# A decoder layer: the projections of the second attention in three one-pass products of high and low parts

## The chip, the cores and the metric

The kernel runs on one core of one Trainium2 chip. The metric is the device time of one execution in microseconds (us), the median of several runs. Engines are called as in the profile: PE is TensorE (its weight loads are PEld), DVE is VectorE, ACT is ScalarE, POOL is GpSimd, and SP is SyncE, which here only issues DMAs (SPq).

## What is computed

x and the context are 8 batches of 256 rows of 256 numbers. Three blocks follow each other, each on layer-normed rows and added to x:

```
x = x + retention(ln(x))                         # q k^T with a decay, no softmax
q = ln(x) @ wq + bq;  k = ctx @ wk + bk;  v = ctx @ wv + bv
x = x + softmax(causal(q k^T) / 16) v @ wo + bo  # 16 heads of 16
x = x + top-1 mixture of 16 experts (256 -> 1024 -> 256), capacity 160 rows
```

The change touches the second line: the three products with wq, wk and wv.

## The kernel before

Each engine has its own instruction list, and semaphores order them. The batches go in four pairs p = 0..3 of 512 rows.

**First part, `retention(p)`.** For p = 0..3 the first attention is made, with a stage of `retention` on each engine. Its own projections (`fold` L1205, `values1` L1216) already use high and low parts: ACT copies the turned rows from PSUM as the high part, DVE subtracts it from PSUM to get the low part (L888), and PE makes three one-pass fp32r products, `PASSES = ((0,0),(1,0),(0,1))`. POOL adds both parts to `xT` (L510), takes the power for the reciprocal deviations (`norm1`, `norm2`: L475, L476), permutes wq and wk by heads once in `retention(0)` (L521), and adds bias rows (L496). DVE waits for `norm2(p-1)` before `apply2` (L847), which makes the normed rows `xn2` of the second attention.

**Second attention's inputs, `project(p, i)`.** Ten pieces a pair. Pieces 0 and 1 turn the normed rows into `xT`, 2 and 3 turn the context rows `cx` into `cT` (L1292, copied by ACT). Pieces 4 and 5 make q, 6 and 7 make k: two fp32 products of 512 columns each (L1296). Pieces 8 and 9 make v: four fp32 products of 256 columns each (L1302). After each of the pieces 4 to 7, ACT writes the first bf16 part (L684), DVE the rest into `qk` (L917), ACT the middle part, and DVE the last part (`split`, L924). SP then stacks these parts into `qst` and `kst` with six DMAs a piece (`stack_parts`, L380 and L385). DVE adds bv into `va` (L935).

Pair 0 is projected inside the first part, at `p == FIRST_PROJECTED` (2), all ten pieces one after the other in two PSUM banks. Pairs 1 to 3 are projected in the step loop.

**Step loop, T.** One step of T is one unit of scores: batch T // 12, twelve units a batch. PE makes scores for the row maxima (L1320 to L1327), DVE takes the maxima (L946, L950), and 15 steps later the shifted scores (L1357, L1361), exponentials (ACT L697), selection (POOL L532) and the weighted sum (L1382) follow, and later the output projection and gate in `visit(b, v)`. The pieces of pair p stand at fixed steps of the 24 steps before it is used:

```python
PIECES = (0, 2, 4, 6, 8, 10, 13, 15, 18, 20)
STACKS = (13, 14, 15, 17)
```

So pair 1 is projected in T = 0..20, pair 2 in 24..44, pair 3 in 48..68. Three PSUM banks hold the scores; `scores` waits for the maxima three units back. The context rows of pair p + 1 are loaded by SP once piece 3 of pair p is made (L369).

**Last part.** Sixteen experts, bound by PE, untouched by the change.

Of the kernel before, what the change touches and what calls it, by code (L numbers as in the profile page):

```python
# [25 lines left out]
P = 128  # L26
# [41 lines left out]
def decoder_layer(nc, x, ctx_in, wq1, wk1, wv1, theta, wq, bq, wk, bk, wv, bv, wo, bo,  # L68
# [6 lines left out]
    with ExitStack() as stack:  # L75
# [21 lines left out]
        wq_s = sb("wq_s", [P, KD, D])  # L97
        wk_s = sb("wk_s", [P, KD, D])
        wv_s = sb("wv_s", [P, KD, D])
        wo_s = sb("wo_s", [P, KD, D])  # L100

        wq_p = sb("wq_p", [P, KD, G, DH, HG])
        wk_p = sb("wk_p", [P, KD, G, DH, HG])
# [3 lines left out]
        gw_c = sb("gw_c", [E, D])  # L107
# [35 lines left out]
        pr = cut([2, 3 * P])  # L143
        again(0)
# [22 lines left out]
        wv1_s = cut([KD, D])  # L167
        again(0)
# [32 lines left out]
        with ExitStack() as attention:  # L201

            def at(name, shape, dt=F32):
                return attention.enter_context(nc.sbuf_tensor(name, shape, dt))
            xT = at("xT", [P, KD, PT])
            cT = at("cT", [P, KD, PT])
# [3 lines left out]
            cx = at("cx", [P, TPP, D])  # L210
            with ExitStack() as early:


                def pair_of_parts(name, width):
                    return tuple(early.enter_context(nc.sbuf_tensor(f"{name}_{part}", [P, KD, width], F32R))[:]
                                 for part in ("high", "low"))
                xT_parts = pair_of_parts("xT", PT)
# [51 lines left out]
        rest_ok, mid_ok = sem("rest_ok"), sem("mid_ok")  # L269

# [36 lines left out]
        def _(sp):  # L307
# [17 lines left out]
            sp.dma_start(cx[:], ctx_v[:, 0:TPP, :]).then_inc(c_in[0], 16)  # L325
# [77 lines left out]
            project(0, 4)  # L403
# [6 lines left out]
            for T in STEPS:  # L410
                for b, v in visits_at(T, SP_VISITS):
                    visit(b, v)
                if turned_at(T) is not None:
                    max_rows(turned_at(T))
                if piece_at(T):
                    project(*piece_at(T))
                if split_at(T, STACKS):
                    stack_parts(*split_at(T, STACKS))
# [36 lines left out]
        def _(pool):  # L455
# [49 lines left out]

            def retention(p):
# [5 lines left out]
                if p + 1 < PAIRS:  # L512
                    norm1(p + 1)
                if p >= 1:
                    norm2(p - 1)
                if p == 0:
                    pool.wait_ge(wb_in, 16 * 6)
                    for w_to, w_of in ((wq_p, wq_s), (wk_p, wk_s)):
                        for k in range(KD):
                            for g in range(G):  # L520
                                pool.tensor_copy(w_to[:, k, g], w_of[:, k, g * P:(g + 1) * P].rearrange(  # L521
                                    "p (h d) -> p d h", h=HG)).then_inc(perm_ok, 1)
# [106 lines left out]
        def _(act):  # L629
# [39 lines left out]
            def project(p, i):  # L669
# [4 lines left out]
                if i < 4:  # L674
                    dst = (xT, cT)[i // 2][:, i % 2, :]
# [129 lines left out]
        def _(dve):  # L805
# [133 lines left out]

            def maxima(b, u, j):  # L940
# [152 lines left out]
            for T in STEPS:  # L1093
# [72 lines left out]
        def _(pe):  # L1166
# [106 lines left out]
            def project(p, i):  # L1273
# [4 lines left out]
                elif i >= 2:  # L1278
                    pe.wait_ge(pj_act, i - 1)
                    if i >= 6:  # L1280
                        pe.wait_ge(rest_ok, i - 5)
                if i in (4, 6):
                    pe.wait_ge(pj_act, 8 * p + i - 2)
# [9 lines left out]
                elif i < 8:  # L1293
                    which, g = (i - 4) // 2, i % 2
                    for k in range(KD):
                        last = pe.matmul(piece_bank(p, i), (wq_p, wk_p)[which][:, k, g].rearrange("p d h -> p (d h)"),  # L1296
                                         (xT, cT)[which][:, k, :], start=(k == 0), stop=(k == KD - 1))
                else:
                    for j in range(2):
                        t = 2 * (i - 8) + j  # L1300
                        for k in range(KD):
                            last = pe.matmul(piece_bank(p, i)[:, j * D:(j + 1) * D], cT[:, k, t * P:(t + 1) * P],  # L1302
                                             wv_s[:, k, :], start=(k == 0), stop=(k == KD - 1), skip_group_check=True)
# [215 lines left out]
            for p in range(PAIRS):  # L1519
# [12 lines left out]
                if p == FIRST_PROJECTED:  # L1532
                    pe.wait_ge(perm_ok, 2 * KD * G)
# [213 lines left out]
```

## Time and profile before

| | |
|---|---|
| median of 3 runs | 410.61 us (409.7 to 411.62) |
| profiled execution, own time | 412.82 us |
| its span | 411.1 us |
| PE busy | 373.1 us (91%) |
| DVE busy | 272.5 us (66%) |
| ACT busy | 179.1 us (44%) |
| POOL busy | 141.7 us (34%) |

Busy times are unions of the instructions' spans. The experts' part starts near 275 us and ends with the span; the first part ends near 73 us, and the step loop lies between.

### The profile page before, as it was taken

How to read it: one execution, taken by the hardware profiler on the slowest of the kernel's cores; microseconds unless marked ns; L12 is line 12 of the kernel's file. 1: busy time of each engine (PE TensorE's matmuls, PEld its weight loads, DVE VectorE, ACT ScalarE, POOL GpSimd, SP SyncE). 2: the span in 40 equal slices, each digit the busy share in tenths (PEclk: the TensorE clock that was granted, in tenths of full speed). 3: DMA queues.
4: the chain of work that ended last, by engine and by line, in shares of the span. 5: the costliest groups of instructions: out<-in, count | busy, mean ns of one | idle time of the engine just before them, and what ended most of it. 6: DMA issues, size and time to landing. Idle time of an engine off the chain costs nothing.

```text
span 411.1 us, 8803 instructions
## 1 busy us (share of the span) xinstructions
PE 373.1 (91%) x3362; PEld 308.5 (75%) x3362; DVE 272.5 (66%) x688; ACT 179.1 (44%) x355; POOL 141.7 (34%) x256
## 2 busy tenths in 40 slices
PE   8898999978799989998898887889899999999993
PEld 7787858745565667567676565789889989989991
DVE  3769866888557878678878525756557746665650
ACT  3221342234465638565655655134435334533430
POOL 4585503024233656435457452701110111011101
PEclk9999999999899999999999989999999999999998
DMA  7984057366410570047101006159999979887000
GB/s 227 352 220 113 4 160 195 73 245 178 128 51 3 159 204 31 27 125 227 44 28 53 30 23 231 64 174 383 370 343 325 310 246 316 294 296 234 27 11 6
DMA packets 61023, 67.10 MB, mean 163 GB/s; under 512 B 13237, under 2 KB 55799, under 8 KB 60981
## 3 DMA queue, kind: packets, MB, share of 16 engines
q1 hardware_dynamic: 58372, 62.19, 48.4%
q0 software_dynamic: 1728, 3.85, 2.7%
q8 instruction: 27, 0.44, 0.4%
q10 hardware_dynamic: 880, 0.50, 0.4%
q14 instruction: 16, 0.12, 0.1%
HBM read 43.04 MB, written 9.51 MB: 128 GB/s over the span
## 4 chain that ended last, share of the span: by engine, by line
PE 61%; DVE 15%; DMA 8%; SPq 6%; issue 4%; POOL 3%; ACT 2%; ACTq 0%; POOLq 0%; DVEq 0%
PE bank L1569 14%; PE bank L1296 6%; PE bank L1587 6%; DMA region_q<-slots 5%; PE bank L1382 4%; PE bank L1602 4%; PE bank L1591 3%; DVE mx L950 3%; PE bank L1440 2%; PE bank L1361 2%; PE bank L1302 2%; DMA bo_s<-in_L_xattn_bo_dram 2%; PE bank L1320 2%; DVE parts L924 2%; PE bank L1428 1%
## 5 line engine op out<-in xcount | busy, mean ns | idle before, releaser
L532 POOL TENSOR_SCALAR_AFFINE_SELECT pT<-pT 128x256 f32<-128x256 f32 (+1 forms) x96 | 46.4, 492 | 50.5 <-ACT pT L697 49.5
L697 ACT ACTIVATE pT<-bank 128x512 f32<-128x512 f32 x96 | 55.3, 597 | 18.2 <-PE bank L1361 9.9
L612 POOL DMA_INDIRECT out_dram<-region_q x20 | 19.5, 974 | 118.9 <-DVE region_q L1128 105.6
L791 ACT ACTIVATE hT_high<-bank 128x384 fp32r<-128x384 f32 (+1 forms) x48 | 21.9, 456 | 68.1 <-PE bank L1569 68.1
L950 DVE TENSOR_REDUCE mx<-bank 128x2 f32<-128x512 f32 x64 | 42.3, 682 | 1.5 <-PE bank L1327 1.2
L1150 DVE SCALAR_TENSOR_TENSOR hT_low<-bank,hT_high 128x384 fp32r<-128x384 f32 (+1 forms) x48 | 24.6, 512 | 27.8 <-ACT hT_high L791 27.7
L1569 PE MATMUL bank<-xdT,region_k 128*128 128x160 f32 x256 | 36.1, 299 | 0.0
L1569 PEld LDWEIGHTS bank<-xdT,region_k 128*128 128x128 f32 x256 | 35.1, 190 | 0.0
L1587 PE MATMUL bank<-w_high,hT_high 128*128 128x256 f32 x128 | 34.1, 293 | 0.0
L1587 PE MATMUL bank<-w_low,hT_high 128*128 128x256 f32 x128 | 32.7, 283 | 0.0
L638 ACT ACTIVATE oT<-bank 128x256 f32<-128x256 f32 (+1 forms) x41 | 17.1, 417 | 32.2 <-PE bank L1382 30.8
L1382 PE MATMUL bank<-pT,region_v 128*32 128x128 f32 (+1 forms) x512 | 28.4, 341 | 0.1
L946 DVE TENSOR_REDUCE mx<-bank 128x4 f32<-128x512 f32 x32 | 21.8, 680 | 7.8 <-PE bank L1320 7.8
L1361 PE MATMUL bank<-region_q,region_k 98*128 98x256 bf16 x128 | 24.9, 279 | 1.2 <-ACT pT L697 1.2
L1587 PEld LDWEIGHTS bank<-w_low,hT_high 128*128 128x128 f32 x128 | 24.5, 192 | 0.0
L1587 PEld LDWEIGHTS bank<-w_high,hT_high 128*128 128x128 f32 x128 | 24.4, 191 | 0.0
L1591 PE MATMUL bank<-w_high,hT_low 128*128 128x256 f32 x128 | 23.1, 283 | 0.0
L1382 PEld LDWEIGHTS bank<-pT,region_v 128*32 128x32 f32 x512 | 13.6, 111 | 12.0 <-issue 5.5
L1325 PE MATMUL bank<-region_k,region_q 96*128 96x128 bf16 x128 | 22.0, 223 | 0.1
L1327 PE MATMUL bank<-region_k,region_q 128*128 128x128 bf16 x128 | 21.9, 222 | 0.0
L568 POOL DMA_INDIRECT slots<-rec,slot_u x16 | 16.9, 1059 | 13.6 <-DMA region_q<-slots 8.0
L984 DVE TENSOR_TENSOR w_low<-region_k,w_high 128x1024 fp32r<-128x1024 f32 x12 | 14.2, 1221 | 8.1 <-ACT w_high L638 8.1
(211 smaller groups left out, 933.6 us busy)
## 6 DMA issues: line engine op xcount, KB each, us to landing
region_k<-in_L_ffn_w_dram SPq DMA_DIRECT2D x14, 1024.0 KB, 7.6
region_w<-in_L_ffn_w_dram SPq DMA_DIRECT2D x7, 1024.0 KB, 7.5
region_v<-in_L_ffn_w_dram SPq DMA_DIRECT2D x7, 1024.0 KB, 6.2
region_q<-parts SPq DMA_DIRECT2D x48, 128.0 KB
region_k<-parts SPq DMA_DIRECT2D x48, 128.0 KB
region_q<-in_L_ffn_w_dram SPq DMA_DIRECT2D x4, 1024.0 KB, 10.1
slots<-blank SPq DMA_DIRECT2D x1, 2600.0 KB, 15.3
region_q<-slots SPq DMA_DIRECT2D x20, 130.0 KB, 3.9
```

The costliest lines, as they stand in the source:

```text
L532: pool.affine_select(out=view, in_=view, compare_op=ALU.is_ge, fill=0.0, base=0, pattern=[[0, heads], [1, P]], channel_multiplier=-1).then ...
L697: act.activation(pT[:, n % 6, :], bank[2 + n % 2], ACT.Exp, scale=1.0 / D ** 0.5).then_inc(exp_ok, 1)
L791: act.activation(hT_parts[0][:, f, :], hidden_rows[:, :, 0:P], ACT.Relu).then_inc(h_high_ok, 1)
L950: dve.tensor_reduce(mx[:, b % 2, 1, h:h + 2], SCORE_BANK[n % 3].rearrange("p (h k) -> p h k", h=2), AX, ALU.max).then_inc(s_max, 1)
L1150: dve.scalar_tensor_tensor(out=hT_parts[1][:, f, :], in0=hidden_rows[:, :, 0:P], scalar=0.0, in1=hT_parts[0][:, f, :].bitcast(F32), op0=AL ...
L1296: last = pe.matmul(piece_bank(p, i), (wq_p, wk_p)[which][:, k, g].rearrange("p d h -> p (d h)"), (xT, cT)[which][:, k, :], start=(k == 0), ...
L1325: pe.matmul(dst[:, i * S:i * S + P], qst[0:KS, p % 2, h, o + P:o + S], kst[0:KS, p % 2, h, o:o + P], start=True, stop=True)
L1361: last = pe.matmul(dst[:, i * S:(i + 1) * S], kst[0:KM, p % 2, h, o:o + P], qst[0:KM, p % 2, h, o:o + S], start=True, stop=True)
L1382: last = pe.matmul(dst, lhs, rhs, start=(kt_ == 0), stop=(kt_ == 1), skip_group_check=True)
L1569: last = pe.matmul(bank[1 + f // 3][:, (f % 3) * CAP:(f % 3 + 1) * CAP], w1_s[e % WR][:, k, f * P:(f + 1) * P], xdT[:, k, e % (2 * J), :], ...
L1587: pe.matmul(dst, hT_parts[0][:, f, :], w2_parts[part][:, e % 2, f, :], start=(f == 0 and part == 0), stop=False)
L1591: last = pe.matmul(dst, hT_parts[1][:, f, :], w2_parts[0][:, e % 2, f, :], start=False, stop=(f == FT - 1))
```

## The change

- wq, wk and wv are kept as fp32r high and low parts. The raw weights move into the region of the first expert's weights. In `retention(0)` POOL's eight permuting copies now write the high parts. A new POOL function `weights_low`, in `retention(1)` between `norm1(2)` and `norm2(0)`, copies wv whole and makes the low parts: eight subtractions of 128x128 in the heads' order and one of 128x512.
- ACT's copies of pieces 0 to 3 write high parts. A new DVE function `low_rows(p, i)` subtracts them from the PSUM bank (four a pair, 128x512). In the step loop it stands one step behind its piece. PE waits for it before it writes the bank again and before pieces 4 and 6.
- Each fp32 product of pieces 4 to 9 becomes three one-pass products.
- The context rows `cx` share the buffer `qk`, so SP loads those of pair p + 1 only after the last `stack_parts` of pair p.
- `gw_c` and `xT` move to other places in memory.

```diff
@@ POOL
+            by_heads = [(which, k, g, w_of[:, k, g * P:(g + 1) * P].rearrange("p (h d) -> p d h", h=HG))
+                        for which, w_of in enumerate((wq_s, wk_s)) for k in range(KD) for g in range(G)]
+
+            def weights_low():
+                pool.tensor_copy(wv_parts[0], wv_s[:]).then_inc(perm_ok, 1)
+                for n, (which, k, g, of) in enumerate(by_heads):
+                    pool.wait_ge(perm_ok, n + 1)
+                    pool.tensor_tensor(wqk_parts[which][1][:, k, g], of,
+                                       wqk_parts[which][0][:, k, g].bitcast(F32), ALU.subtract).then_inc(w_low_ok, 1)
+                pool.wait_ge(perm_ok, 2 * KD * G + 1)
+                pool.tensor_tensor(wv_parts[1], wv_s[:], wv_parts[0].bitcast(F32), ALU.subtract).then_inc(w_low_ok, 1)
...
                 if p + 1 < PAIRS:
                     norm1(p + 1)
+                if p == 1:
+                    weights_low()
                 if p >= 1:
                     norm2(p - 1)
@@ DVE
+            def low_rows(p, i):
+                dve.wait_ge(pj_act, 8 * p + i + 1)
+                parts_T = (rows_T, ctx_T)[i // 2]
+                dve.tensor_tensor(parts_T[1][:, i % 2, :], piece_bank(p, i), parts_T[0][:, i % 2, :].bitcast(F32),
+                                  ALU.subtract).then_inc(rows_low, 1)
...
                 if p == FIRST_PROJECTED:
                     for i in range(10):
+                        if i < 4:
+                            low_rows(0, i)
...
+                if piece_at(T - 1) and piece_at(T - 1)[1] < 4:
+                    low_rows(*piece_at(T - 1))
                 if rows_at(T):
                     apply2(*rows_at(T))
@@ PE
+                if 1 <= i <= 4:
+                    pe.wait_ge(rows_low, 4 * p + i)
...
                     pe.wait_ge(pj_act, i - 1)
+                    pe.wait_ge(rows_low, min(i - 1, 4))
...
                 if i in (4, 6):
-                    pe.wait_ge(pj_act, 8 * p + i - 2)
+                    pe.wait_ge(rows_low, 4 * p + i - 2)
...
                     for k in range(KD):
-                        last = pe.matmul(piece_bank(p, i), (wq_p, wk_p)[which][:, k, g].rearrange("p d h -> p (d h)"),
-                                         (xT, cT)[which][:, k, :], start=(k == 0), stop=(k == KD - 1))
+                        for a, b in PASSES:
+                            last = pe.matmul(piece_bank(p, i), wqk_parts[which][a][:, k, g].rearrange("p d h -> p (d h)"),
+                                             (rows_T, ctx_T)[which][b][:, k, :], start=(k == 0 and a == b),
+                                             stop=(k == KD - 1 and b == 1))
@@ SP
-            def project(p, i):
-                if i == 4 and p + 1 < PAIRS:
-                    sp.wait_ge(pj_pe, 10 * p + 4)
-                    sp.dma_start(cx[:], ctx_v[:, TPP * (p + 1):TPP * (p + 2), :]).then_inc(c_in[p + 1], 16)
...
+                if n == 2 * G - 1 and p + 1 < PAIRS:
+                    sp.dma_start(cx, ctx_v[:, TPP * (p + 1):TPP * (p + 2), :]).then_inc(c_in[p + 1], 16)
```

The pieces 8 and 9 change as the pieces 4 to 7 do.

## Rows read from the trace of the kernel before

**Rows 1.** The page: shares of the chain that ended last, by engine.

```profile
PE 61%; DVE 15%; DMA 8%; SPq 6%; issue 4%; POOL 3%; ACT 2%; ACTq 0%; POOLq 0%; DVEq 0%
```

**Rows 2.** Busy time by stretch: PE, PEld, DVE, ACT, POOL, then clock and DMA.

```profile
73.00:110.00 37.00, 29.33 (x262) 20.75 (x260) 28.64 (x58) 13.03 (x23) 8.78 (x15) 1.00 0.59 172
110.00:154.00 44.00, 41.22 (x407) 29.56 (x405) 32.33 (x74) 25.33 (x51) 19.34 (x36) 0.96 0.34 98
```

**Rows 3.** Timeline of PE, both kinds of product: start, duration, line, count.

```profile
14.10 0.40 PE L1212 MATMUL bank<-xT_high,gram_low 128*128 128x512 f32 x1
...
16.43 0.39 PE L1212 MATMUL bank<-xT_low,gram_high 128*128 128x512 f32 x1
16.65 0.28 PE L1222 MATMUL bank<-wv_high,xT_high 128*128 128x256 f32 x1
...
18.92 0.28 PE L1222 MATMUL bank<-wv_high,xT_low 128*128 128x256 f32 x1
...
50.14 3.70 PE L1296 MATMUL bank<-xT,wq_p 128*128 128x512 f32 x8 [0.20 <-ACT cT L638]
...
57.35 3.72 PE L1302 MATMUL bank<-wv_s,cT 128*128 128x256 f32 x16
```

**Rows 4.** Timeline of POOL up to 40 us.

```profile
10.04 1.27 POOL L504 TENSOR_TENSOR wv_low<-region_w,wv_high 128x512 fp32r<-128x512 f32 x1 [2.08 <-ACT wv_high L638]
...
19.27 1.49 POOL L521 COPY wq_p<-wq_s 128x128 f32<-128x128 f32 x4 [2.23 <-DMA bo_s<-in_L_xattn_bo_dram]
...
29.84 1.04 POOL L476 TENSOR_TENSOR rstd<-vare,mhalf 128x4 f32<-128x4 f32 x1
34.18 0.23 POOL L475 TENSOR_SCALAR vare<-mv 128x4 f32<-128x4 f32 x1 [3.31 <-DVE mv L839]
...
36.27 2.92 POOL L496 TENSOR_TENSOR xs<-xs,bo_s 128x256 f32<-128x256 f32 x4 [0.73 <-DVE xn L847]
```

**Rows 5.** The chain that ended last, 30 to 42 us.

```profile
30.91 1.38 DVE region_q L829 x4
...
35.80 2.11 DVE xn L847 x4
37.92 1.21 DVE xT_low L888 x2
...
39.17 3.01 PE bank L1212 x12
```

**Rows 6.** Timeline of DVE and ACT while pair 0 is projected.

```profile
48.57 2.20 DVE L847 TENSOR_SCALAR xn<-xs,mv,rstd 128x256 f32<-128x256 f32 x4
...
52.16 0.69 ACT L684 ACTIVATE parts<-bank,cols 128x512 bf16<-128x512 f32 x1 [1.59 <-PE bank L1296]
```

**Rows 7.** SP's queue: pair 0's last stack DMAs; context loads, us to landing.

```profile
68.31 1.89 SPq L385 DMA_DIRECT2D region_k<-parts  x3
...
cx<-in_ctx_dram SPq DMA_DIRECT2D x4, 512.0 KB, 5.9
```

**Rows 8.** The chain that ended last in steps 2 to 11: first and last maximum.

```profile
77.47 0.69 DVE mx L950
...
86.88 0.61 DVE mx L950
```

**Rows 9.** PE's two longest waits of the first 120 us, and the clock behind the second.

```profile
13.76 0.50 PE L1212 MATMUL bank<-xT_high,gram_high 128*128 128x512 f32 x1 [1.57 <-DVE xT_low L888]
...
109.82 0.40 PE L1320 MATMUL bank<-region_k,region_q 128*128 128x128 bf16 x4 [2.24 <-DMA region_k<-parts]
...
109.80:115.00 5.20, 5.18 (x53) 4.05 (x54) 2.11 (x4) 3.20 (x6) 1.45 (x3) 0.67 0.02 5
```

**Rows 10.** Timeline of pair 2's projection: DVE before piece 4, PE at pieces 4 and 9.

```profile
119.51 0.42 DVE L994 TENSOR_TENSOR o_n<-bank,rden 128x256 f32<-128x256 f32 x1
...
119.47 1.88 PE L1296 MATMUL bank<-xT,wq_p 128*128 128x512 f32 x4
...
145.38 1.99 PE L1302 MATMUL bank<-wv_s,cT 128*128 128x256 f32 x8 [1.14 <-DVE region_v L935]
```

More of the change, by code:

```diff
@@ L95, in decoder_layer, with weight_parts @@
         ones_b = sb("ones_b", [P, P], BF16)
-        wq_s = sb("wq_s", [P, KD, D])
-        wk_s = sb("wk_s", [P, KD, D])
-        wv_s = sb("wv_s", [P, KD, D])
         wo_s = sb("wo_s", [P, KD, D])
-        wq_p = sb("wq_p", [P, KD, G, DH, HG])
-        wk_p = sb("wk_p", [P, KD, G, DH, HG])
+        def weight_parts(name, shape):
+            return tuple(stack.enter_context(nc.sbuf_tensor(f"{name}_{part}", shape, F32R))[:]
+                         for part in ("high", "low"))
+        wqk_parts = (weight_parts("wq", [P, KD, G, DH, HG]), weight_parts("wk", [P, KD, G, DH, HG]))
+        wv_parts = weight_parts("wv", [P, KD, D])
         gw_s = sb("gw_s", [E, D])
@@ L106, in decoder_layer @@
         gw_mv = sb("gw_mv", [E, 2])
-        gw_c = sb("gw_c", [E, D])
         gwT = sb("gwT", [P, KD, E])
@@ L143, in decoder_layer @@
         pr = cut([2, 3 * P])
+        gw_c = cut([D], rows=E)
         again(0)
@@ L167, in decoder_layer @@
         wv1_s = cut([KD, D])
+        wq_s, wk_s, wv_s = cut([KD, D]), cut([KD, D]), cut([KD, D])
         again(0)
@@ L204, in at, with in_parts @@
                 return attention.enter_context(nc.sbuf_tensor(name, shape, dt))
-            xT = at("xT", [P, KD, PT])
-            cT = at("cT", [P, KD, PT])
+            def in_parts(name):
+                return tuple(attention.enter_context(nc.sbuf_tensor(f"{name}_{part}", [P, KD, PT], F32R))[:]
+                             for part in ("high", "low"))
+            rows_T, ctx_T = in_parts("rows"), in_parts("ctx")
             qk = at("qk", [P, G, PT])
@@ L209, in decoder_layer @@
             xs = at("xs", [P, NT, D])
-            cx = at("cx", [P, TPP, D])
+            cx = qk[:].rearrange("p g t -> p (g t)").rearrange("p (t d) -> p t d", d=D)
             with ExitStack() as early:
@@ L216, in pair_of_parts @@
                                  for part in ("high", "low"))
+                xT = early.enter_context(nc.sbuf_tensor("xT", [P, KD, PT], F32))
                 xT_parts = pair_of_parts("xT", PT)
@@ L269, in decoder_layer @@
         rest_ok, mid_ok = sem("rest_ok"), sem("mid_ok")
+        rows_low, w_low_ok = sem("rows_low"), sem("w_low_ok")
         s_pe, s_max, m_pe, m_ok = sem("s_pe"), sem("s_max"), sem("m_pe"), sem("m_ok")
@@ L401, in visit @@
                                  ).then_inc(row_out[b % 2], 16)
-            project(0, 4)
             for n in range(2 * G):
@@ L517, in retention @@
                     pool.wait_ge(wb_in, 16 * 6)
[L518 to L522, printed above, removed]
+                    for which, k, g, of in by_heads:
+                        pool.tensor_copy(wqk_parts[which][0][:, k, g], of).then_inc(perm_ok, 1)
                 if 1 <= p <= 2:
@@ L674, in project @@
                 if i < 4:
-                    dst = (xT, cT)[i // 2][:, i % 2, :]
+                    dst = (rows_T, ctx_T)[i // 2][0][:, i % 2, :]
                     copy(dst, piece_bank(p, i)).then_inc(pj_act, 1)
@@ L1301, in project @@
                         for k in range(KD):
-                            last = pe.matmul(piece_bank(p, i)[:, j * D:(j + 1) * D], cT[:, k, t * P:(t + 1) * P],
-                                             wv_s[:, k, :], start=(k == 0), stop=(k == KD - 1), skip_group_check=True)
+                            for a, b in PASSES:
+                                last = pe.matmul(piece_bank(p, i)[:, j * D:(j + 1) * D],
+                                                 ctx_T[a][:, k, t * P:(t + 1) * P], wv_parts[b][:, k, :],
+                                                 start=(k == 0 and a == b), stop=(k == KD - 1 and b == 1),
+                                                 skip_group_check=True)
                 last.then_inc(pj_pe, 1)
@@ L1532, in _ @@
                 if p == FIRST_PROJECTED:
-                    pe.wait_ge(perm_ok, 2 * KD * G)
+                    pe.wait_ge(w_low_ok, 2 * KD * G + 1)
                     pe.wait_ge(x1_ok, TPP * FIRST_PROJECTED)
```

4 lines of the change are left out of this document (1 added, 3 removed).

## The prediction

> **What bounds the kernel now.** I read the page first, then the stretches, the chain that ended last in order of time, and the timelines of each engine where that chain passes the edited lines. The page gives PE 61% of the chain and DVE 15% [rows 1], but what PE time is worth differs by stage. In the first part the chain goes DVE, PE, DVE: at 35.8 us it stands on `apply2`, then on DVE's low parts of the first attention, and only then on PE's `fold` [rows 5]. In steps 2 to 11 it stands on DVE's maxima, back to back, since no exponentials run yet: DVE is busy 28.64 of 37 us there and PE waits for it [rows 2, 8]. Steps 13 to 23 hang on SP: 24 stack DMAs, after which PE waits 2.24 us for the last to land [rows 9]. From T = 24 on PE is busy 41.22 of 44 us and is the bound, with DVE busy 32.33 [rows 2]. The same holds for pair 3. The sum below is made against the profiled execution (own time 412.82 us, span 411.1); that time is 2.2 us above the median of 410.61, to which I add the sum.
>
> **Products.** A one-pass product of 512 columns follows the one before at (16.43 - 14.10)/10 = 0.233 us, one of 256 columns at (18.92 - 16.65)/19 = 0.119 us. The fp32 product appears as two records: 3.70 us less the last one's tail for 8 records of 512 columns is 0.45 a record with its load, so 0.86 to 0.90 a product; 16 records of 256 columns take 3.6, so 0.45 a product [rows 3]. Three passes cost 0.70 against 0.87 and 0.36 against 0.44. A pair has eight of each: 8 x 0.17 + 8 x 0.08 = 2.0 us less on PE, 8 us over four pairs. This counts only where PE is the bound.
>
> **POOL's new work.** `weights_low` stands between `norm1(2)`, which ends at 30.88, and `norm2(0)`, which now starts at 34.18 [rows 4]. It issues ten instructions. The subtraction of 128x512 is 1.27 us. For one of 128x128 I go on the line through 0.73 (128x256, L496) and 1.27 (128x512): 0.46, eight are 3.7; the permuting copy of the same tile, 0.37, is the bound below and 0.73 the bound above [rows 4]. The contiguous copy of wv lies between one 128x128 copy (0.4) and four (1.5); I take 1.2, as the bytes are those of the four. The sum is 6.2 us (4.7 to 8.6), so `norm2(0)` starts at 37.1 and everything behind it is 2.9 us late (1.4 to 5.1). Queued behind it: `apply2(0)` on DVE (35.80), behind that DVE's L888, and PE's `fold(2)` waits for that [rows 5]. DVE has no idle time from there to the end of `apply2(1)`, so nothing takes it back: **+2.9**.
>
> POOL then runs beside DVE's `apply1(2)`. Where L847 and POOL's L496 overlap, four tiles on DVE take 2.20 us, and POOL's tile stays at 0.73 [rows 4, 6]. I charge nothing, since DVE waits for POOL afterwards anyway. The Trainium skill (SBUF — State Buffer, Who interferes with whom) says that a VectorE instruction in a 2-port mode and a GpSimd instruction block each other whole, whichever starts second; by it the sum would be higher by the DVE tiles that POOL waits for. As a mechanism of this kernel that is a rival below.
>
> **Pair 0's projection.** PE now needs the low rows. `low_rows(0, 0)` stands behind `apply2(1)`, which ends at 50.77 [rows 6]; one costs 0.61 (1.21 for two) [rows 5]. In the old clock: low rows 0 and 1 at 51.4 and 52.0, piece 2 turned at 51.4 to 51.9 and copied by ACT (0.6) to 52.6, low rows 2 at 53.3, 3 at 53.9; piece 4 (waits for low rows 3 of 4) starts at 53.4, against 50.14 before. Then pieces 4 to 7 at 1.4 each, if DVE and ACT keep up (ACT's part is 0.69 [rows 6], DVE's about the same, then the bank is free: about 0.2 lost), and 8 and 9 at 1.45: end at 62.3 against 61.0. DVE's last `va` ends 1.8 late, for which `retain(2)` waits. SP begins to stack 2.7 later, and its 24 DMAs, which now end at 70.2 [rows 7], have some slack inside, so they end at 72.4, +2.2; T = 0 waits for them. Both give **+2.0** (bounds 1.2 and 3).
>
> **The clock.** A PE wait of 1.57 us left the granted clock at its full level (2.4 GHz); behind the one of 2.24 us the clock was at 0.67 over 5.2 us, that is at the 1.2 GHz level for most of it, and 0.33 x 5.2 = 1.7 us were lost [rows 9]. The change makes two larger gaps: `fold(2)` waits from 38.7 to 42.1 (3.4 us), and PE does 1 us of work between 48.5 and 53.4. Each may cost up to 1.7 us. I count one of them, **+1.7** (0 to 3.2).
>
> **Pair 1, T = 0 to 11.** DVE is the bound [rows 8], and gets four low rows of 0.61 and a wait of 0.3 for ACT at the first: **+2.8** (2.2 to 3.2). PE's saving there is hidden. The stack's SP chain starts behind it and is of the same length, so T = 24 is as late. The new load of `cx` (512 KB) is issued at about 72.8 old clock for pair 1 and has to land before piece 2 at T = 4, about 80.5 with the shifts; a context load takes 5.9 us [rows 7], so it is hidden by about 1.8; without that cover T = 4 would wait. For pair 2 it stands ahead of the maxima rows of batch 1 on SP's queue, which are needed at T = 27: 0.5 us of issue, hidden by three steps. Moving `xT` and `gw_c` costs nothing: their readers are done before the new neighbours are written.
>
> **Pairs 2 and 3.** PE-bound. Low rows 0 to 2 fall where DVE has idle time. Low rows 3 stands behind `visit(b, 0)`, whose L994 ends at 119.9, and piece 4 started at 119.5 to 119.6 [rows 10]: it now waits until 120.5, +0.9. Against that pieces 4 to 7 save 4 x 0.33. Piece 8 lies beside a DVE chain and saves nothing; piece 9, which PE waits for DVE to begin [rows 10], saves 0.3. Sum -0.8 a pair, **-1.6** (0 to -4 for both; -4 is the whole of PE's 2 us a pair).
>
> **Sum.** 2.9 + 2.0 + 1.7 + 2.8 - 1.6 = +7.8. I round to +7.5, since SP's and DVE's waits partly cover each other. That is 418.1 by the median and 420.3 for the profiled execution.
>
> **Rivals.**
> - PE pays in full: POOL's and DVE's work is hidden, and four pairs save 2.0 each, 402.6. For it speaks PE's 91%; against it the chain, which names DVE and POOL at just the edited places. It decides if `weights_low` takes under 3.3 us (then `norm2(0)` isn't late) and the maxima in T = 2 to 11 aren't back to back. For POOL that is under half of my sum. Chance 0.08.
> - The delays cover each other and the clock stays up: POOL 1.4, pair 0 1.2, pair 1 2.2, pairs 2 and 3 -4: +0.8, 411.4, no change that shows. Chance 0.12.
> - Only the clock stays up, or POOL is faster: +4 to +6, 415. Chance 0.22.
> - Both gaps drop the clock: 7.8 + 1.5 = +9.3, 419.9. Chance 0.12.
> - POOL waits for each of the four DVE tiles of `apply1(2)` (1.38 us in all [rows 5]), which run while `weights_low` begins: +1.4 on all the above, 419.5. In the rows POOL's tile beside L847 is no longer than elsewhere, against it. Chance 0.08.
> - The late `cx` load lands behind the stack traffic at over 8 us and T = 4 waits: +2 more, 420. Chance 0.05, within the range.
>
> My forecast has 0.33. A change of 0.5% (2 us) is about what a measurement of this kernel tells from none. Slower by more: 0.80; within: 0.12; faster: 0.08. The range 411.5 to 422.5 leaves out the first rival, about half of the second, and the cases where two of the late ones meet (0.06).
>
> **What the profile would show.** POOL: ten instructions of about 6 us from 30.9, and `norm2(0)` at 37. PE: a gap of over 3 us before `fold(2)`, and a granted clock below 1 behind it or at pair 0's piece 4. DVE: 16 low rows of about 0.65 us each. T = 24 starts at about 119 (109.8 now), and the 88 us (twice the 44 of [rows 2]) from there to T = 72 shrink by 1 to 2. PE busy falls by about 8 us less what a low clock adds. I am wrong if POOL's work ends by 34, if T = 0 to 11 doesn't get longer by four low rows, or if pairs 2 and 3 give back the full 4 us or get longer.

## The result and the profile after

The changed kernel takes 427.82 us (median of four runs, 426.54 to 428.96) against 410.15 us (409.58 to 411.62): ratio 1.0417, 95% interval 1.0378 to 1.0456 (the ratio is formed from all the runs, so it differs a little from that of the medians). It is slower, as forecast, but by 17.7 us and not by 7.5, and outside the range. The 13.7 us between the two profiled executions also lie outside it, on top of 410.6. The profiled execution of after has an own time of 426.54 us and a clock of 0.982; before's had 412.82 and 0.988.

The page of after: busy time by engine, then the chain that ended last.

```profile
PE 371.6 (87%) x3426; PEld 317.5 (75%) x3426; DVE 283.1 (67%) x704; ACT 179.4 (42%) x355; POOL 147.5 (35%) x266
...
PE 58%; DVE 17%; issue 6%; DMA 6%; POOL 5%; SPq 4%; ACT 2%; POOLq 0%; ACTq 0%; DVEq 0%
```

Against [rows 1] PE fell from 61 to 58% of the chain, and POOL and DVE rose from 3 and 15 to 5 and 17%: the added work is partly on the chain. PE is busy 371.6 us (373.1 on the page of before), in a span 13.7 us longer.

Timeline of POOL in after (start, duration, line, tile), the place of [rows 4]:

```profile
30.77 0.61 POOL L509 CAST wv_high<-region_w 128x512 fp32r<-128x512 f32 x1
31.34 2.13 POOL L512 TENSOR_TENSOR wq_low<-region_w,wq_high 128x128 fp32r<-128x128 f32 x4
33.44 1.93 POOL L512 TENSOR_TENSOR wk_low<-region_w,wk_high 128x128 fp32r<-128x128 f32 x4
35.32 1.27 POOL L515 TENSOR_TENSOR wv_low<-region_w,wv_high 128x512 fp32r<-128x512 f32 x1
36.56 0.23 POOL L474 TENSOR_SCALAR vare<-mv 128x4 f32<-128x4 f32 x1
```

`weights_low` takes 5.8 us, and `norm2(0)` starts at 36.56, 2.38 later than before. While it runs, DVE's four tiles of `apply1(2)` are slower than in [rows 5] (2.36 us against 1.38):

```profile
30.74 2.36 DVE L839 TENSOR_SCALAR region_q<-xs,mv,rstd 128x256 f32<-128x256 f32 x4 [0.91 <-POOL rstd L475]
```

PE in after, `fold(2)` and pair 0's turned pieces (the bracket is the idle time before and what ended it), the place of [rows 5]; and the stretch behind the second gap (PE, PEld, DVE, ACT, POOL busy, then granted clock):

```profile
41.40 0.50 PE L1232 MATMUL bank<-xT_high,gram_high 128*128 128x512 f32 x1 [1.85 <-DVE xT_low L898]
...
49.75 1.04 PE L1315 MATMUL bank<-cst,xn 128*128 128x128 f32 x8
53.69 1.66 PE L1315 MATMUL bank<-cst,qk 128*128 128x128 f32 x8 [2.90 <-issue]
```

```profile
54.00:58.00 4.00, 3.56 (x13) 2.55 (x12) 1.57 (x3) 1.19 (x2) 0.25 (x1) 0.57 0.00 0
```

`fold(2)` is 2.23 late. The profile names no releaser for the gap of 2.90 us; by the code PE waits there for the first low row, which DVE ends at 53.6. Behind the gap the clock was at 0.57, mostly the 1.2 GHz level.

Then the two kernels stage by stage: T = 24 to 35, 36 to 47, 48 to 59, 60 to 71, each from the first score product of its first step. Before, then after:

```profile
109.82:129.94 20.12, 19.21 (x191) 13.67 (x191) 12.04 (x21) 12.86 (x24) 5.77 (x12) 0.92 0.09 28
129.94:153.38 23.44, 21.57 (x211) 15.45 (x208) 19.66 (x54) 12.09 (x26) 13.57 (x24) 1.00 0.56 160
153.38:173.98 20.60, 19.37 (x208) 14.06 (x208) 15.58 (x43) 14.25 (x30) 11.48 (x28) 1.00 0.09 29
173.98:197.15 23.17, 21.23 (x211) 15.41 (x208) 18.45 (x50) 11.97 (x26) 9.33 (x19) 1.00 0.57 163
```

```profile
118.27:140.09 21.82, 19.18 (x194) 14.05 (x195) 14.32 (x25) 12.95 (x24) 5.74 (x12) 0.92 0.07 24
140.09:163.71 23.62, 20.33 (x224) 16.09 (x220) 20.45 (x55) 12.40 (x27) 13.73 (x24) 1.00 0.58 164
163.71:187.79 24.08, 19.32 (x212) 14.79 (x212) 17.27 (x45) 13.97 (x29) 11.53 (x28) 1.00 0.12 42
187.79:211.24 23.45, 20.17 (x223) 16.06 (x220) 19.57 (x52) 12.46 (x27) 9.45 (x19) 1.00 0.57 160
```

To read these, subtract PE's busy time from each stage's length. In T = 48 to 59 PE's idle time goes from 20.60 - 19.37 = 1.23 us to 24.08 - 19.32 = 4.76, with the clock at 1.00 in both: that stage alone loses 3.48 us. In T = 36 to 47 and 60 to 71 PE is busy 1.24 and 1.06 us less, and the stages are not shorter (+0.18, +0.28): the saving turns into idle time.

Where the profiled executions part:

| point | before | after | difference | forecast |
|---|---|---|---|---|
| `norm2(0)` starts | 34.18 | 36.56 | +2.38 | +2.9 |
| first maximum of the scores | 73.63 | 79.22 | +5.59 | +6.6 |
| T = 24 starts | 109.82 | 118.27 | +8.45 | +9.4 |
| T = 72 starts | 197.15 | 211.24 | +14.09 | +7.8 |
| own time | 412.82 | 426.54 | +13.72 | +7.5 |
| median | 410.15 | 427.82 | +17.67 | +7.5 |

Up to T = 24 the sum holds within about a microsecond. Pairs 2 and 3, forecast at -1.6, cost +5.64; that they get longer is one of the signs by which the prediction said it would be wrong. The last row adds 3.95 us that no profile shows: before's profiled execution was 2.67 us above its median, after's 1.28 below. Of these, 0.8 lies in the four runs of before: the median of the 54 executions of it that stand beside the experiments is 410.9.

PE's waits in after within T = 48 to 59, where that stage loses its time, and DVE in front of the first of them:

```profile
169.38 0.38 PE L1389 MATMUL bank<-region_q,region_k 98*128 98x256 bf16 x2
171.65 0.66 PE L1315 MATMUL bank<-cst,qk 128*128 128x128 f32 x4 [1.89 <-DVE rows_low L953]
...
174.91 0.66 PE L1315 MATMUL bank<-cst,qk 128*128 128x128 f32 x4 [0.69 <-DVE ctx_low L953]
...
177.86 0.51 PE L1320 MATMUL bank<-rows_high,wq_high 128*128 128x512 f32 x1 [0.95 <-DVE ctx_low L953]
```

```profile
169.34 0.19 DVE L1032 COPY logits<-bank 128x32 f32<-128x32 f32 x1 [0.39 <-PE bank L1482]
169.57 0.25 DVE L1038 MAX8 top<-logits 128x8 f32<-128x16 f32 x2
...
170.84 0.15 DVE L1052 SCALAR_TENSOR_TENSOR gsm<-top,rec 128x2 f32<-128x2 f32 x1
170.92 0.68 DVE L953 TENSOR_TENSOR rows_low<-bank,rows_high 128x512 fp32r<-128x512 f32 x1
171.52 0.67 DVE L966 TENSOR_REDUCE mx<-bank 128x2 f32<-128x512 f32 x1
```

A piece is written to one PSUM bank. Before, ACT's copy set it free. Now it is free only when DVE has also read it in `low_rows`, and that stands in DVE's queue behind the router's part of a visit (L1032 to L1052, 1.7 us). PE, with its scores and products in a fixed order behind piece 2, waits 1.89 us. Over T = 24 to 71 PE's waits for low rows come to 5.5 us in six places (L1315: 2.9 in three and 0.7 in one; L1320: 1.9 in two). That is nearly the whole account: 5.5 for the low rows, 2.1 of waits at T = 48 and T = 72 (below) and 0.4 of other idle time, less 2.4 of PE's busy time, make the +5.64.

The second halves end with SP. By the code, the first product of T = 48 and of T = 72 waits for all 24 stack DMAs of its pair. SP's last ones of pair 3 in after, and PE's first product of T = 72:

```profile
207.53 1.88 SPq L385 DMA_DIRECT2D region_k<-parts  x3
```

```profile
211.24 0.38 PE L1348 MATMUL bank<-region_k,region_q 128*128 128x128 bf16 x4 [1.27 <-issue]
```

They are issued by 209.41 and have landed 1.8 us later, and there PE starts. In before the last is issued by 195.26 and T = 72 starts at 197.15, 1.9 later; for T = 48 the two are 151.55 and 153.38 there, 161.77 and 163.71 in after. In before PE came to these points with nothing to wait for, just when the stack had landed; in after it waits 0.86 and 1.27 us. So the stack did not hold PE up there before, but it stood right behind it, and PE can't get past it.

### The profile page after: what moved, and what is told of

The parts are those of the page before. It is cut to its first block, busy times and chain, and to the rows that moved or that the text cites. A ratio compares the mean times of both kernels' runs of the same rounds, so it can differ in the third digit from the quotient of the medians.

```text
span 424.8 us, 8965 instructions
## 1 busy us (share of the span) xinstructions
PE 371.6 (87%) x3426; PEld 317.5 (75%) x3426; DVE 283.1 (67%) x704; ACT 179.4 (42%) x355; POOL 147.5 (35%) x266
## 4 chain that ended last, share of the span: by engine, by line
PE 58%; DVE 17%; issue 6%; DMA 6%; POOL 5%; SPq 4%; ACT 2%; POOLq 0%; ACTq 0%; DVEq 0%
PE bank L1597 16%; PE bank L1615 7%; PE bank L1320 4%; PE bank L1410 3%; DVE mx L966 3%; PE bank L1630 3%; PE bank L1619 3%; DMA region_q<-slots 2%; PE bank L1468 2%; DMA bo_s<-in_L_xattn_bo_dram 2%; DVE parts L934 2%; PE bank L1315 2%; PE bank L1328 2%; DVE mx L962 1%; PE bank L1232 1%
## 5 line engine op out<-in xcount | busy, mean ns | idle before, releaser
L1619 PEld LDWEIGHTS bank<-w_high,hT_low 128*128 128x128 f32 x128 | 18.8, 192 | 0.0
```

What stands on the lines that cost most here:

```text
L1619: last = pe.matmul(dst, hT_parts[1][:, f, :], w2_parts[0][:, e % 2, f, :], start=False, stop=(f == FT - 1))
```

## The experiments

All ratios are to the kernel before, with 95% intervals. Before was measured again beside each group of experiments (medians 410.6 to 411.3 us) and after was not, and against all 54 of these executions after would be at 1.040 and not 1.0417. Comparisons with after are therefore made in microseconds, with its 427.82.

**Which part costs: the products, the weights or the rows.**

Products alone. The three passes all take the high parts; no low part is made.

```diff
-                if p == 1:
-                    weights_low()
...
+                if p == 1:
+                    pool.tensor_copy(wv_parts[0], wv_s[:]).then_inc(perm_ok, 1)
...
-                        if i < 4:
-                            low_rows(0, i)
...
-                        for a, b in PASSES:
+                        for n in range(3):
```

> The gain alone: three one-pass products for each fp32 one as in the change, but all three of the high parts, so the low parts and their corrections are left out of the computation; no low rows on DVE, no low parts on POOL, no waits for them. The context rows keep the shared buffer. By the theory that PE's time counts wherever PE is busy, 8 us less than before, ratio 0.980. By mine, it counts in pair 0 (1 to 2 us) and in the first half of pairs 2 and 3 (0.7 each), while DVE's maxima hide it in T = 2 to 11 and SP's stack DMAs in the second halves: 2.5 to 3.5 us less than before, ratio 0.992 to 0.994.

Measured: 0.9994 (0.9955 to 1.0032), 410.23 us. Its four stages from T = 24:

```profile
110.23:128.17 17.94, 17.05 (x194) 13.23 (x195) 11.93 (x21) 12.52 (x24) 5.74 (x12) 1.00 0.07 23
128.17:152.18 24.01, 20.35 (x223) 16.10 (x220) 20.83 (x56) 12.40 (x27) 13.73 (x24) 1.00 0.57 160
152.18:172.15 19.97, 18.76 (x212) 14.73 (x212) 14.61 (x40) 13.86 (x29) 11.49 (x28) 1.00 0.16 52
172.15:194.41 22.26, 20.16 (x224) 16.05 (x221) 18.43 (x50) 12.10 (x27) 9.45 (x19) 1.00 0.59 168
```

0.992 to 0.994 was expected. The page has PE at 367.2 us against 373.1, so the saving on PE is there (5.9 of the 8 us forecast), and the measurement shows none of it. Part is lost where SP's stack DMAs end last (T = 36 to 47 is 24.01, not under 23.44, with 3.66 us of PE idle). Part may go to the clock: its mean over twelve runs was 0.979, against 0.988 for before.

Low weights made, low rows not, and the other way round:

Without rows:

```diff
-                if piece_at(T - 1) and piece_at(T - 1)[1] < 4:
-                    low_rows(*piece_at(T - 1))
```

Without weights:

```diff
-                if p == 1:
-                    weights_low()
```

> The changed kernel without DVE's low rows and the waits for them; each product takes the high rows three times, so the rows' low parts are left out of the computation, while POOL still makes the low parts of the weights. If the costs add up, this has POOL's cost alone over the run of the products only (ratio 0.999): norm2(0) 2.4 us late and a clock that falls in some runs, so 3 us, ratio 1.006 to 1.010. Rival, that POOL's late work costs most of the 16 us: ratio above 1.02.

> The changed kernel without the low parts of the weights on POOL, which are left out of the computation (each product takes the high weights three times), while DVE makes all sixteen low rows and PE waits for them. By the theory that the queue in which the low rows stand is what costs, this has nearly all: pair 0 3.4, T = 2 to 11 2.8, pairs 2 and 3 4.5, and a clock that falls in pair 0, 12 to 13 us, ratio 1.030 to 1.034. Rival (POOL): under 1.02.

Measured: with the weights only 1.004 (1.0012 to 1.0068), 412.74 us; with the rows only 1.0405 (1.036 to 1.0451), 427.73 us. The first was expected at 1.006 to 1.010 and the second at 1.030 to 1.034, so the weights cost less and the rows more. The low rows carry the loss: with the rows alone the kernel is as slow as with the whole change (427.73 and 427.82 us). POOL's ten instructions cost 0.5% over the products alone, and beside the low rows 0.1 us, which is no difference.

The profiles of the second kernel and of the products alone show where the low rows cost. The first maximum comes at 78.35 and not 72.86 (+5.5), T = 24 at 118.21 and not 110.23 (+2.5 more), T = 72 at 210.87 and not 194.41 (+8.5 more). In the first and in the last of these some 1.7 us are a low clock (52 to 60 us, T = 24 to 35) that the execution with the products alone did not have.

**Is it the order?**

`weights_low` behind `norm2(0)`:

```diff
-                if p == 1:
-                    weights_low()
                 if p >= 1:
                     norm2(p - 1)
+                if p == 1:
+                    weights_low()
```

> The changed kernel, with POOL's low parts of the weights made behind norm2(0) instead of ahead of it. Theory of order (time is lost where work stands ahead of something urgent in an engine's queue): norm2(0) starts at 34.2 instead of 36.6 us, fold(2) at 39.2 instead of 41.4, and the whole is 2.2 to 2.4 us shorter, a ratio of about 1.036. Rival, throughput (DVE and POOL have too much to do and share a port, so order doesn't matter): POOL's 5.9 us delay its next sums and the deviation of pair 3 instead, and the ratio stays at 1.042.

Measured: 1.0396 (1.0355 to 1.0438), 428.08 us, no gain over 427.82. POOL and DVE of this kernel, and the clock behind:

```profile
34.28 1.04 POOL L475 TENSOR_TENSOR rstd<-vare,mhalf 128x4 f32<-128x4 f32 x1
...
46.77 1.04 POOL L475 TENSOR_TENSOR rstd<-vare,mhalf 128x4 f32<-128x4 f32 x1
```

```profile
47.84 1.38 DVE L839 TENSOR_SCALAR region_q<-xs,mv,rstd 128x256 f32<-128x256 f32 x4 [5.02 <-POOL rstd L475]
```

```profile
54.00:58.00 4.00, 1.94 (x8) 1.57 (x8) 2.73 (x5) 1.09 (x2) 2.10 (x3) 0.50 0.00 0
58.00:62.00 4.00, 3.92 (x9) 3.14 (x10) 0.95 (x2) 0.79 (x2) 0.00 (x0) 0.50 0.00 0
```

`norm2(0)` was back at its old time, and the same 5.8 us then stood before `norm1(3)`: DVE waited 5.02 us, PE 5.23, and the clock was at the lower level for 8 us. POOL's work was moved from one chain to the next.

Low rows ahead of the visits in each step:

```diff
+                if piece_at(T - 1) and piece_at(T - 1)[1] < 4:
+                    low_rows(*piece_at(T - 1))
                 if T == STATS_AT:
```

> The changed kernel, with the low rows of the step loop placed right behind the step's maxima, ahead of the visits. Theory of order: in T = 48 to 59 the low rows of piece 1 no longer stand behind visit 4 of batch 2 and PE's wait of 1.9 us before piece 2 goes, with about as much at pieces 3 and 4; the 24 steps from T = 48 take 45 instead of 47.5 us, T = 24 to 47 are 0.5 shorter or equal, ratio about 1.035. Rival, throughput: the visits are then late by the same 0.65 us a time and the gate's chain takes the time; ratio 1.042. A third, that SP's stack DMAs bound T = 39 to 48 and 63 to 72, says that whatever is won in T = 24 to 35 and 48 to 59 is kept, since the chain starts with them.

Measured: 1.036 (1.0318 to 1.0401), 426.83 us. Its T = 24 to 71:

```profile
121.21:142.41 21.20, 19.23 (x194) 14.28 (x195) 14.27 (x25) 13.08 (x24) 5.76 (x12) 0.92 0.07 22
142.41:165.90 23.49, 20.35 (x224) 16.10 (x221) 20.34 (x54) 12.40 (x27) 13.76 (x24) 1.00 0.59 164
165.90:188.36 22.46, 19.52 (x212) 14.67 (x212) 17.41 (x45) 14.10 (x29) 11.59 (x28) 1.00 0.13 46
188.36:211.63 23.27, 20.16 (x224) 16.06 (x220) 19.40 (x52) 12.47 (x27) 9.52 (x19) 1.00 0.58 161
```

T = 48 to 59 recovers 1.6 of its 3.5 us, all four stages 2.55 us; the median only 1 us, and the intervals of the two kernels overlap. In its profile T = 24 came 2.9 us later than in after. The first maximum was already 2.5 us late (81.70), and the edit changes nothing ahead of it: so much does one execution differ from another.

`apply2(1)` behind pair 0's low rows:

```diff
-                if 1 <= p <= 2:
+                if p == 1:
                     for i in range(TPP):
                         apply2(p - 1, i)
...
                         if i < 4:
                             low_rows(0, i)
+                        if i == 3:
+                            for t in range(TPP):
+                                apply2(1, t)
```

> The changed kernel, with DVE's normed rows of pair 1 made behind pair 0's four low rows instead of ahead of them. Theory of order: piece 2 starts about 2.1 us earlier (51.6 instead of 53.7), PE's gap of 2.9 us before it shrinks to under 1, the clock stays at 2.4 GHz there, and SP's first stack DMA comes 2 to 3.5 us earlier; ratio about 1.035. Rival, throughput or the stack as the bound: the first stack DMA comes at the same time because ACT, DVE and PE take turns anyway, and the ratio falls by under 0.002.

Measured: 1.0402 (1.0351 to 1.0452), 428.93 us. PE's wait before the context piece fell from 2.90 to 1.02 us as intended, but the first stack DMA came at 59.25 (59.10 in after), and the clock was down in other places: 0.58 in 42 to 46, 0.57 in 154 to 158, 0.50 in 174 to 178. No gain. The low clock at 42 to 46 lies ahead of the place that the edit was to speed up, and piece 4 started at 55.60 (55.78 in after), so this execution doesn't tell a busy ACT, DVE and PE from the clock as what took the 1.9 us back.

The two gaps filled with products nobody reads, to hold the clock:

```diff
+                if p == 2:
+                    stay_warm(28, 5)
...
+                    if i == 2:
+                        pe.wait_ge(v_dve, FIRST_PROJECTED + 1)
+                    if i <= 4:
+                        stay_warm((40, 8, 10)[i - 2], 5)
                     pe.wait_ge(pj_act, i - 1)
```

> The changed kernel with bf16 products that nobody reads in PE's two new gaps: 28 before fold(2), and 40, 8 and 10 before pieces 2, 3 and 4 of pair 0. Theory of the clock: its level stays at 2.4 GHz from 40 to 64 us in the profile, and 2 to 3 us come back, ratio 1.035; the spread of the runs (426.5 to 429.0 us) gets smaller. Rival: the stack's SP chain and DVE hide what the clock costs there, and the ratio stays at 1.040 to 1.042.

Measured: 1.0407 (1.0354 to 1.0459), 427.49 us. Windows of this kernel:

```profile
54.00:58.00 4.00, 3.99 (x32) 3.27 (x28) 1.69 (x3) 1.75 (x3) 0.00 (x0) 1.00 0.00 0
...
154.00:158.00 4.00, 4.00 (x46) 3.17 (x46) 2.16 (x6) 1.28 (x3) 0.81 (x3) 0.77 0.88 255
...
170.00:174.00 4.00, 3.96 (x36) 2.91 (x37) 2.82 (x9) 2.20 (x7) 0.66 (x2) 0.50 0.00 0
```

The clock stayed at 1.00 up to 150 us, the first stack DMA was 1.4 us earlier (57.68); then it fell at 150 to 158 and 166 to 178, where after's profile has none. Keeping the clock up early gives nothing that the median shows (427.49 against 427.82), as the rival said, so the early fall isn't what makes the kernel slow.

**Is it the wait for the bank?** The low rows' work is kept, but it subtracts in SBUF and doesn't read the bank, so that ACT's copy alone sets it free. The products still wait for the low rows.

```diff
-                dve.tensor_tensor(parts_T[1][:, i % 2, :], piece_bank(p, i), parts_T[0][:, i % 2, :].bitcast(F32),
-                                  ALU.subtract).then_inc(rows_low, 1)
+                dve.tensor_tensor(parts_T[1][:, i % 2, :], parts_T[0][:, i % 2, :].bitcast(F32),
+                                  parts_T[0][:, i % 2, :].bitcast(F32), ALU.subtract).then_inc(rows_low, 1)
...
-                if 1 <= i <= 4:
-                    pe.wait_ge(rows_low, 4 * p + i)
...
-                    pe.wait_ge(rows_low, min(i - 1, 4))
```

> The changed kernel with DVE's sixteen low rows made at the same places and of the same size, but from the high rows in SBUF (their difference with themselves, so the rows' low parts are left out of the computation). PE no longer has to wait for them before it writes the PSUM bank again; the waits ahead of the products stay. Theory of the wait: most of the 16 us of the low rows is PE waiting for the bank in pair 0 (piece 2 starts near 51.5 instead of 53.7 us) and in pairs 2 and 3 (no wait of 1.9 us before piece 2 of pair 3), while T = 2 to 11 stay 2.7 longer: ratio 1.022 to 1.028. Rival, DVE's time: ten more us on DVE cost the same wherever PE waits, ratio 1.038 to 1.042.

Measured: 1.0207 (1.0158 to 1.0256), 419.93 us.

```profile
118.78:136.72 17.94, 17.05 (x195) 13.25 (x195) 14.22 (x25) 12.53 (x24) 6.36 (x12) 1.00 0.08 27
136.72:160.70 23.98, 20.36 (x224) 16.11 (x220) 20.79 (x56) 12.41 (x27) 13.73 (x24) 1.00 0.57 159
160.70:181.69 20.99, 18.87 (x211) 14.67 (x212) 17.43 (x44) 13.87 (x29) 12.87 (x28) 1.00 0.15 51
181.69:205.16 23.47, 20.17 (x223) 16.07 (x220) 19.59 (x52) 12.47 (x27) 9.48 (x19) 1.00 0.57 160
```

DVE has as much to do as in after (72.0 us in the four stages against 71.6), and yet T = 24 to 35 takes 17.94 us and not 21.82, T = 48 to 59 takes 20.99 and not 24.08. Of the 3.88 in the first, 1.75 is idle time of PE and the rest the clock, which didn't fall here; the 3.09 in the second is 2.64 idle time at equal clock. Of the 15.1 us that the low rows cost (427.82 against 412.74), 7.9 come back when the bank is free earlier: half. What the profiles show directly is less, the 4.4 us of idle time. Another 3.6 go with a clock that fell in after's execution and not in this one (2.1 in T = 24 to 35, where before's had fallen as well, and 1.5 behind T = 72). Whether the wait causes such falls isn't shown.

Up to T = 24 nothing was won (first maximum at 79.66, T = 24 at 118.78). In pair 0 the piece did start earlier, as expected, and then PE waited for the same low rows ahead of its product:

```profile
51.62 1.15 PE L1312 MATMUL bank<-cst,qk 128*128 128x128 f32 x8 [0.25 <-ACT rows_high L648]
55.96 0.76 PE L1317 MATMUL bank<-rows_high,wq_high 128*128 128x512 f32 x1 [3.20 <-DVE rows_low L953]
```

So the bank's wait costs in pairs 2 and 3. The other half of the loss lies ahead of T = 24, as the kernel with the weights only shows: its first maximum comes at 75.47, 4.2 us before this one's, and its T = 24 at 112.13, another 2.5 before. The 4.2 fall in pair 0, where the products wait for low rows that stand behind `apply2(1)`, the 2.5 in T = 0 to 23 with four low rows, where DVE bounds up to T = 11.

Four of its sixteen low rows took 0.90, 1.05 and twice 1.20 us and not 0.68. Both their operands lie in SBUF, and POOL was at work beside each: on its masks at 162.63 (1.05), on a bias tile that itself took 1.17 us and not 0.73 beside the second of 1.20. The Trainium skill (SBUF — State Buffer, Who interferes with whom) says that a VectorE instruction with two SBUF inputs contends with a GpSimd instruction that reads SBUF; these four agree, and this experiment's DVE was so a little slower than after's.

**Can the change be made to pay?** ACT makes the high parts, POOL makes the low parts in its idle places, low rows stand first, `apply2(1)` later:

```diff
+            def weights_high(which, w_of):
+                for k in range(KD):
+                    for g in range(G):
+                        copy(wqk_parts[which][0][:, k, g], w_of[:, k, g * P:(g + 1) * P].rearrange(
+                            "p (h d) -> p d h", h=HG)).then_inc(perm_ok, 1)
...
+                    weights_low(slice(0, 4))
...
+                if p == 1:
+                    pool.wait_ge(xn1_ok, 3)
+                    weights_low(slice(4, 8))
```

> The whole change with its work in another order: ACT instead of POOL makes the high parts of wq, wk and wv (nine copies, in its idle time of the first part), POOL makes the low parts behind its bf16 rows (four), behind DVE's apply1(2) (four) and behind apply1(3) (wv), the low rows of the step loop stand ahead of the visits, and the normed rows of pair 1 behind pair 0's low rows. Theory of order: POOL's 2.4 us go and 1 us is won because POOL copies nothing while DVE waits for its xT; pair 0 costs 1 to 1.5 instead of 3.4; T = 2 to 11 still costs 2.8, pairs 2 and 3 2 instead of 4.5: ratio 1.015 to 1.02. Rival, throughput: DVE's 10 us of low rows are what costs, and the ratio stays above 1.03.

Measured: 1.0217 (1.0165 to 1.0268), 420.59 us; first maximum at 75.47 (79.22 in after). Half of the loss is gone, 7.2 us, more than the three reorderings gave one by one (none, 1.0 us, none). In the profiles 3.75 us are won up to the first maximum and 2.4 in T = 24 to 71. Alone, the first had only moved its delay to the next chain, and the third had bought no earlier stack (here SP's first stack DMA is at 55.01). This kernel also has ACT make the high parts, so how much the order alone gives isn't shown.

Before, with only its permuting copies moved to ACT:

```diff
-                                pool.tensor_copy(w_to[:, k, g], w_of[:, k, g * P:(g + 1) * P].rearrange(
-                                    "p (h d) -> p d h", h=HG)).then_inc(perm_ok, 1)
...
+                if p == 1:
+                    permute(wk_p, wk_s)
```

> The kernel before, with the eight permuting copies of wq and wk made by ACT in its idle time (four behind v1 of pair 0, four in retention(1)) instead of by POOL. From the rows of POOL, which copies from 19.3 to 22.1 us and then is 2 us late with xT of pair 1: xT ends 2 us earlier, and 1 to 2 us of it reach the end, ratio 0.995 to 0.998. Rival: DVE's chain of the first part takes it back, ratio 1.000.

Measured: 0.9992 (0.9962 to 1.0022), 411.02 us. `fold(2)` came 1.08 us earlier (38.09), and nothing of it reached the end, as the rival said.

The same, with ACT issuing six of the 24 stack DMAs of a pair:

```diff
+            def stack_first(p, m):
+                which, c = m // 3, [c for c, combo in enumerate(COMBOS) if combo[m // 3] == 0][m % 3]
+                act.wait_ge(pj_act, 8 * p + 5 + 2 * which + 1)
...
+                act.dma_start((qst, kst)[which][c:KS:len(COMBOS), p % 2, HG:2 * HG, :],
+                              parts[:, which, 1, 0, :]).then_inc(stack_in[p], 16)
```

> As the one before, and six of the 24 stack DMAs a pair are issued by ACT (in pair 0 behind its middle parts, later one a step in six steps), so SP's chain is 3.9 us shorter. Theory that this chain bounds T = 13 to 23: PE's wait of 2.2 us at T = 24 goes and with it the low clock behind it, pair 0's stack is there 3 us earlier than needed, and the whole is 3 to 5 us shorter than before, ratio 0.988 to 0.993. Rival, ACT's time: an issue holds ACT 0.6 us a step and its exponentials come late, which PE then waits for: ratio 1.000 or above.

> The whole change in the better order of e8, and six of the 24 stack DMAs a pair issued by ACT. Theory that SP's chain of stack DMAs holds back what PE's shorter products give in T = 36 to 47 and 60 to 71: those 12 steps take 21.5 instead of 22.7 and 22.1 us, pair 1 gains 2 to 3 at T = 24, ratio 1.008 to 1.013 against 1.022 of e8. Rival: PE and DVE bound them as much, ratio 1.018 or more.

The second of these is the better order of the change with ACT's stack DMAs. Measured: on the old products **0.9915 (0.9885 to 0.9945), 407.86 us**, the fastest kernel here, ahead of both; with the change 1.0111 (1.0062 to 1.016), 415.0 us; both as expected. The end of SP's queue for pair 1 in the first, and PE's first product of T = 24:

```profile
99.62 3.85 SPq L385 DMA_DIRECT2D region_k<-parts  x6
```

```profile
106.90 0.40 PE L1340 MATMUL bank<-region_k,region_q 128*128 128x128 bf16 x4
```

SP's stack DMAs of a pair end at 103.5 instead of 108, and T = 24 starts at 106.90 (109.82) with no wait before it and the clock at 1.00 behind it: [rows 9] is gone. The Trainium skill (DMA: Bandwidth & Descriptors, Issuing engines are not separate DMA queues) says that issuing from several engines only saves the time that it takes the sequencer to issue, which is usually small; here it was what counted, 0.64 us for each of 24 in a row. The gain lies there: T = 24 comes 2.92 us earlier, T = 24 to 35 is 1.5 shorter with the clock up, and T = 36 to 71 take as long as before. T = 60 to 71 with the old products, then with the change:

```profile
169.89:192.69 22.80, 21.36 (x211) 15.39 (x208) 17.91 (x49) 12.19 (x26) 9.62 (x19) 1.00 0.58 165
176.26:198.12 21.86, 20.27 (x224) 16.03 (x220) 17.85 (x49) 12.30 (x26) 9.66 (x19) 1.00 0.61 172
```

The stage is 0.94 us shorter and PE 1.09 less busy: there PE's saving shows at last. T = 36 to 47 takes 24.05 us with the change against 23.70 and not 21.5 as expected. It ends in a wait of 0.91 us, by the code for the stack, whose last transfer ACT had issued by 149.39: 4.6 us before PE starts at 154.00, where 1.8 were enough above. SP had issued the next context rows (512 KB) at 148.21, just ahead of it; that these held it up wasn't tested. The change as a whole costs 7.1 us on top of this base.

## Why the prediction was wrong

**The step that failed is "Pairs 2 and 3".** It said: "PE-bound. Low rows 0 to 2 fall where DVE has idle time", charged one wait of 0.9 a pair for low rows 3, and set PE's saving against it: -1.6. Measured +5.64. That is 7.2 of the 10.2 us by which the medians pass the forecast; 3.95 are the medians against the profiles, and the rest of the sum was 1 too high. Three things in it:

- The low rows' work fits DVE's idle time, but PE can't wait for idle time. The wait on the bank before pieces 1 to 4 ties PE to DVE's queue up to four times a pair, behind maxima and visits. It was listed as an added wait and priced once, at piece 4 (0.9, seen as 0.95 twice). Piece 2's wait of 1.89 and the others were not looked for, though [rows 10] show a visit in DVE's queue just where low rows 3 would stand. Without the bank's wait the kernel is 1.8% faster (419.93 us against 427.82).
- The saving of PE in the second halves (T = 36 to 47, 60 to 71) was taken as worth time. PE can't end those stages before SP's 24 stack DMAs have landed, as in steps 13 to 23, which the prediction had seen for pair 1; in before the two came together. In after PE is busy 2.3 us less there, and the two stages together are 0.46 longer.
- With neither low rows nor low weights these pairs take 84.18 us against 87.33 before, of which 1.7 is a low clock that only before's execution had. So the products give 1.4 us there, of the 4 that PE's time promised.

**Products.** The passes are as short as read, and without low parts PE is 5.9 us less busy, of the 8 forecast. The worth is off: 0.9994. In after itself PE's busy time fell by 1.5 us.

**POOL's new work.** 5.8 us against 6.2 forecast; the 128x128 subtraction 0.5 against 0.46, the contiguous copy 0.61 against 1.2. The sum is near because two misses are of opposite sign. It moved `norm2(0)` by 2.38 against 2.9, and without low rows it costs 0.5% over the products alone. The port rival's sign is there, but on DVE's side: the four tiles of L839 beside it took 2.36 us and not 1.38, and DVE waited for POOL afterwards anyway, as was said.

**Pair 0 and the clock.** 2.0 + 1.7 forecast; the first maximum is 5.59 late, 3.2 beyond POOL's part. The gap before `fold(2)` was 1.85 us, not over 3, and the clock stayed up; behind the second gap (2.90) it fell, as one of the two was counted to, and cost 0.43 x 4 = 1.7 us. That leaves 1.5 for the low rows, against 2.0.

**T = 0 to 11.** +2.8 forecast. From the first maximum to the maxima rows' DMA it takes 18.04 us against 15.30: +2.74, four low rows in a stage that DVE bounds. The late load of `cx` held up nothing.

**The clock over runs.** The sum took the two medians to differ as the profiled executions do. They differ by 3.95 us more, 0.8 of it in the four runs of before. The mean clock was 0.988 in the 54 runs of before and 0.975 in after's four, so 5.1 and 10.9 us of full clock were missing. Within the runs of one kernel a microsecond so missing goes with about 0.5 us of own time (fitted over all kernels here), which makes an estimate of 2.7 us of the 17.7. It isn't shown by an experiment: the one that filled the gaps saw the falls elsewhere.

What stays open: how much of the low rows' cost at each place is the clock, since the places of the low clock differ from one execution to the next and a profile shows one of them.

## What to carry to other kernels

- When a second engine comes to read a PSUM bank, the writer may use it again only when the later of the two has read it. Price that wait at every reuse of the bank, by what stands ahead of the reader in its queue at that step, not by the engine's mean idle time.
- A saving on the busiest engine counts only in the stages that it ends. Split the span into stages, and ask of each which queue ends last and which stands right behind it. Here a queue of 24 small DMAs ends one of the six stages up to T = 72 and comes level with PE in two more. Moving six of them to another engine gained 0.85% (with eight copies moved too, which alone gain nothing), 5.9 us less work on PE nothing that was measured.
- A delay that is taken away alone can come back in the next chain, as POOL's 5.8 us did. Several moves together gained 7.2 us here, one by one 1 us at most.

## What was unexpected of the hardware

The length of a gap doesn't settle what the clock does. Before T = 24 PE waited 2.24 us in before and 3.29 in after, with a low clock behind both; it waited 3.07 us there in the kernel with the products alone and 2.38 in the one with the bank freed, and the clock stayed at 1.00. And with products put into the early gaps the clock stayed up there and fell 90 us later, in stages where after's execution had it in full. The one does not follow from the other: in the kernel with `apply2(1)` moved, without such products, it fell at the same later places (154 to 158, 174 to 178).
